# Attention: a burst of values placed between a unit's transposes and the next scores

## The diff under test

In the body of TensorE's loop, the block that issues the scores of unit n + LEAD moves behind the block that issues the burst. The order at the steps with n % 4 == 1 was transposes, scores, burst and is transposes, burst, scores. At the other steps, and on all other engines, nothing differs; no instruction is added or taken away.

```diff
             def body(b, first=False, last=False):
                 for n in range(UB):
                     transpose_probs(b, n)
-                    if n + LEAD < UB:
-                        score(b, n + LEAD)
-                    elif not last:
-                        score(b + 1, n + LEAD - UB)
                     if n % QUAD == 1:
+
                         g = n // QUAD - 1
                         if g >= 0:
                             weigh_values(b, g)
                         elif not first:
                             weigh_values(b - 1, GB - 1)
+                    if n + LEAD < UB:
+                        score(b, n + LEAD)
+                    elif not last:
+                        score(b + 1, n + LEAD - UB)
```

## What the kernel has to compute

```python
# attention, once for each of B = 8 batches, N = 512 tokens, H = 16 heads, DH = 64
xn = layernorm(x, g_in)
q = (xn @ Wq).reshape(b, n, H, DH).transpose(0, 2, 1, 3) * scale
kv = xn @ Wkv
k, v = (kv[..., :DH], kv[..., DH:])          # one k and v for all heads
k = jnp.concatenate([nk, k], axis=1)         # a null key and value in front
v = jnp.concatenate([nv, v], axis=1)
sim = jnp.einsum('bhid,bjd->bhij', q, k) + bias
sim = jnp.where(causal_mask, neg, sim)
sim = jnp.where(mask_p[:, None, None, :], sim, neg)
attn = jax.nn.softmax(sim, axis=-1)
out = jnp.einsum('bhij,bjd->bhid', attn, v)
out = out.transpose(0, 2, 1, 3).reshape(b, n, INNER)
out = layernorm(out @ Wo, g_out)
# x = x + out; behind it a mixture of 8 experts (2 picked per token) and a shared expert
```

## Baseline

| what | before |
|---|---|
| device time, median of 3 runs | 1724.18 us (1720.36 to 1724.95) |
| profiled execution, its own time | 1718.5 us |
| its span in the profile | 1716.8 us |
| TensorE (PE) busy | 1605.2 us, 94% |
| VectorE (DVE) busy | 974.8 us, 57% |
| ScalarE (ACT) busy | 715.4 us, 42% |
| GpSimd (POOL) busy | 750.7 us, 44% |
| matmuls for scores, first pass / second pass (line 919) | 220.8 us / 185.2 us, 640 each |
| transposes of probabilities (line 931) | 234.9 us, 1280 |
| matmuls of the bursts (line 951) | 168.5 us, 2560 |
| mean granted TensorE clock | 0.971 of full |

### Its profile

How to read it: one execution, slowest core, us unless ns; L and a number is a source line. 1 busy time by engine, 2 the same in 40 slices (tenths; PEclk the granted TensorE clock), 3 DMA queues, 4 the chain that set the end, 5 groups by cost and what they waited for, 6 DMA issues and landing times. The chain is left out here.

```text
span 1716.8 us, 36642 instructions
## 1 busy us (share of the span) xinstructions
PE 1605.2 (94%) x10364; PEld 1352.7 (79%) x10365; DVE 974.8 (57%) x2954; ACT 715.4 (42%) x1823; POOL 750.7 (44%) x1305
## 2 busy tenths in 40 slices
PE   6899987999999999996999988989999999899998
PEld 4777866988898898895888867768777788688886
DVE  5444526877787787775555557523333433366564
ACT  3222325776686777773222222134333343311221
POOL 1000235787686687784555551432222222133222
PEclk9999998999999999998999988899999999899999
DMA  6676658786686686766444440053475433246333
GB/s 234 221 235 226 219 196 249 212 240 199 193 234 197 190 237 200 213 209 185 157 154 147 151 178 27 13 211 107 175 296 194 155 109 108 88 136 208 98 110 111
DMA packets 172363, 301.34 MB, mean 176 GB/s; under 512 B 16658, under 2 KB 64322, under 8 KB 170196
## 3 DMA queue, kind: packets, MB, share of 16 engines
q1 hardware_dynamic: 141922, 234.81, 42.7%
q0 software_dynamic: 11200, 35.73, 7.1%
q10 hardware_dynamic: 19122, 29.52, 5.0%
HBM read 186.99 MB, written 113.00 MB: 175 GB/s over the span
## 5 line engine op out<-in xcount | busy, mean ns | idle before, releaser
L798 DVE CUSTOM_DVE_ANT_0 scores<-psum,resident 128x514 f32<-128x514 f32 (+3 forms) x512 | 246.0, 490 | 96.7 <-issue 96.4
L872 ACT ACTIVATE probs<-scores,lowest 128x514 f32<-128x514 f32 (+3 forms) x512 | 283.6, 557 | 29.5 <-DVE lowest L798 24.2
L770 POOL TENSOR_SCALAR probs<-probs,rsums 128x512 f32<-128x512 f32 (+3 forms) x512 | 264.4, 527 | 0.0
L919 PE MATMUL psum<-keys,queries 128*128 (+4 forms) x640 | 220.8, 353 | 27.4 <-DMA queries_and_ones<-q_hi_d 16.8
L931 PE MATMUL psum<-ident,probs 128*128 128x128 f32 x1280 | 234.9, 283 | 1.3 <-POOL probs L770 1.2
L919 PE MATMUL psum<-keys_lo_and_mask,queries_and_ones 128*128 (+4 forms) x640 | 185.2, 298 | 0.0
L931 PEld LDWEIGHTS psum<-ident,probs 128*128 128x128 f32 x1280 | 152.1, 142 | 27.6 <-POOL probs L770 18.4
L951 PE MATMUL psum<-probsT,v_now 128*64 128x128 f32 x2560 | 168.5, 278 | 0.9 <-DVE probsT L813 0.9
L919 PEld LDWEIGHTS psum<-keys,queries 128*128 128x128 f32 x640 | 127.3, 199 | 34.7 <-issue 18.1
L951 PEld LDWEIGHTS psum<-probsT,v_now 128*64 128x64 f32 x2560 | 137.7, 137 | 14.7 <-issue 2.2
L881 ACT ACTIVATE probsT<-psum 128x512 f32<-128x512 f32 (+2 forms) x192 | 94.1, 490 | 114.6 <-PE psum L931 102.5
(11 more groups left out here) (246 smaller groups left out, 3742.1 us busy)
## 6 DMA issues: line engine op xcount, KB each, us to landing
ys_d<-y_out ACTq DMA_DIRECT2D x71, 256.0 KB, 2.0
q_hi_d<-q_hi SPq DMA_DIRECT2D x64, 256.0 KB, 2.5
q_lo_d<-q_lo SPq DMA_DIRECT2D x64, 256.0 KB, 2.8
queries<-q_hi_d SPq DMA_DIRECT2D x64, 256.0 KB, 3.7
queries<-q_lo_d SPq DMA_DIRECT2D x64, 256.0 KB, 4.2
queries_and_ones<-q_hi_d SPq DMA_DIRECT2D x64, 256.0 KB, 4.4
oT_d<-o_out SPq DMA_DIRECT2D x64, 256.0 KB, 2.3
o_in<-oT_d SPq DMA_DIRECT2D x32, 512.0 KB, 4.0
```

The source lines that it names most:

```text
L770: pool.tensor_scalar(out=row, in0=row, scalar1=rsums[:, n % RING:n % RING + 1], scalar2=1.0, op0=ALU.mult, op1=ALU.mult).then_inc(probs_sc ...
L798: dve.tensor_tensor_reduce(out=scores[n % 4][:, 0:CK[i]], in0=score_psum(n), in1=bias_of(resident, i, h), scale=1.0, scalar=3.0e38, op0=AL ...
L872: act.activation(probs[n % RING][:, 0:CK[i]], scores[n % 4][:, 0:CK[i]], ACT.Exp, bias=lowest[:, n % 4:n % 4 + 1], scale=-1.0, accum_out=s ...
L919: last = pe.matmul(whole[:, lo:hi], qs[hp % 2][:, n % 2, i * P:(i + 1) * P], ks[:, bass.ds((b % 2) * (AHEAD + S) + lo, hi - lo)], start=(p ...
```

## Timing with the edit

The kernel now needs 0.78% more time.

| what | before | with the change |
|---|---|---|
| device time, median | 1721.11 us (6 runs, 1717.34 to 1724.95) | 1735.38 us (6 runs, 1729.53 to 1737.55) |
| ratio, 95% interval | | 1.0078 [1.0057, 1.0099] |
| span of the profiled execution | 1716.8 us | 1735.8 us |
| attention, start of the first score matmul to that of the last burst matmul | 512.7 us (265.8 to 778.5) | 527.5 us (267.6 to 795.1) |

The kernel is 0.78% slower, some 13 us, and the two profiled executions differ by 14.8 us in attention alone. Their spans differ by 19.0 us: with the change the slowest of the six runs was the profiled one (1737.55 us), before one of the faster (1718.5 us), so the trace has the parts of the cost, and the medians its size. The number of instructions is the same, 36642, and so is TensorE's work.

A forecast was written before the change was run, and what follows sets the result against it. The prediction took TensorE to bound the kernel, busy 97.6 us of a 100 us stretch of attention. Its terms, 13 us and 0 to 2 us, were summed as +11 to +13 us, giving 1735 us, range 1718 to 1749.

The forecast's parts named there:

- The wait for the bank, 64 x 0.2 = 13 us: At the 64 first-half bursts TensorE stands 0.2 us each until VectorE has moved the PSUM bank out: 13 us lost.
- The gaps move, not vanish: Around each burst on TensorE, the 0.35 us before it and idle 0.17 us behind it only change neighbours.
- the rival by which it would vanish (1716 us): Idle 0.17 us between burst and transposes vanishes at 128 bursts: 22 us less, 13 us lost, about 1716 us; faster: chance 0.2.
- whether VectorE would be idle to take them: At the scores moved behind a burst: coming later, they still meet an idle VectorE; no separate size given.
- The second-half bursts, 0 to 2 us: At second-half bursts the last copy of probabilities ends at 602.12, transposes at 602.30; just fits, 0 to 2 us in all.

## Looking back

### Why the prediction was right in its number and wrong in its terms

The prediction said 1735 us, from one term: the first-half bursts (n % 8 = 5), arriving earlier, would each wait 0.2 us for their PSUM bank, 13 us in all, while the gaps around a burst would only move. A burst is the block of 20 matmuls that multiplies four units' probabilities with the values; the bank is the one into which it writes, and VectorE must have moved it out before. The kernel took 1735.38 us (1.0078 [1.0057, 1.0099] of before). The sign and the size held; two of its steps did not, and two effects of opposite sign were missing. That the size held was luck.

**The main cause.** Two losses of like size make up the slower kernel, and one gain takes part of them back. The first is even, 10.2 us in the profiled executions: a burst now stands where its slow edges replace a fast passage between matmuls, 0.028 us, and no longer a slower one, 0.113 to 0.122 us; the bursts' wait for the bank is within it. The second is 7.6 us at batch ends (the last 16 of a batch's 64 steps): a head pair's last scores now stand behind the first-half burst, and they are the signal on which the next loads of queries are issued. Where a batch ends, keys and mask go first in that queue, and the queries land too late: the scores waited for them for 9.09 us over six places, against 3.23 us before. At batch begins (the first 16 steps) 4.7 us came back.

The runs bear this out in part. With only the first-half bursts moved the kernel was 0.48% slower; with only the second-half bursts moved, whose data are always there, it was 1.0000 [0.9984, 1.0017]. With both waits taken away (the bank moved out one step earlier, the keys loaded three head pairs earlier) the new order ran at 0.9991 [0.9977, 1.0004] of the kernel before, and the old order with the same two edits at 0.9978 [0.9960, 0.9996]: of the 0.78 points that the change cost, 0.13 remained, about 2 us. That does not make the waits the whole cause. Between those two kernels the trace still has 8.4 us of even loss, and it is covered by 9.8 us that came back at batch begins.

**The wait for the bank, 64 x 0.2 = 13 us: mis-sized, it was 4.0 us at most.** The step reckoned from the moment at which the scores used to start behind the transposes. But scores follow transposes in 0.028 us and a burst follows them in 0.203 us at best, so most of the 0.2 us passes anyway. With the bank moved out 0.77 us ahead of the burst, the gap was 0.204 us; with the change it was 0.267 us in the mean; 64 x 0.063 = 4.0 us. With the bank moved out early attention took only 2.1 us less.

**"The gaps move, not vanish": wrong, they grew.** The step took the gaps around a burst to be as long in the new order, and read 0.35 us from scores to burst; that distance holds both matmuls of those scores, and from the start of the last of them it was 0.205 us. The idle 0.17 us behind a burst did move ahead of the scores, as forecast, and the rival by which it would vanish (1716 us) fell with that. But a burst has about 0.203 us on either side (start to start), whatever stands there, and it used to replace the slow hand-over from scores to transposes (0.113 to 0.122 us), where it now replaces the fast one from transposes to scores (0.028 us). A head pair took 7.626 us in the new order with both waits taken away and 7.496 us in the old with the same: 64 x 0.130 = 8.3 us. A kernel in which each burst was cut in two around the scores confirmed what a burst's edges cost: 42 us slower in its one run, with 0.205 to 0.211 us ahead of the second part although it waits for no semaphore.

**Not foreseen: the query loads at batch ends**, +7.6 us in attention of the profiled executions. The prediction asked of the moved scores only whether VectorE would be idle to take them, not what else hangs on their semaphore.

**Not foreseen: what comes back at batch begins**, 4.7 us with the change and 9.8 us between the two kernels without waits. There TensorE waits for VectorE, which turns its loop around; in the new order that wait is shorter, and so is the slow stretch behind it. It cancels the 8.3 us that the burst's dearer edges cost in those two kernels, so the 7.6 us expected between them were not measured as device time. Why the turn is shorter is open; it was shorter in all four kernels in which the first-half burst had moved, and there ScalarE branched back 0.35 us ahead of VectorE and not 0.8 to 1.3 us.

**The second-half bursts, 0 to 2 us: right as a time, for another reason.** VectorE's copy of the probabilities ended 0.86 us ahead of the burst in the row read, and from 300 us on a single burst waited for such a copy, for 0.9 us, with the change as before. Their hand-overs cost 5.1 us evenly in the trace, yet the timed runs with only these bursts moved show nothing beyond 3 us either way; on top of the first-half bursts they cost 0.30 of a point, 5 us (1.0078 against 1.0048, intervals that overlap).

The sum of the profiled executions in attention is +10.2 (even) +7.6 (batch ends) -4.7 (batch begins) +1.7 (rest) = 14.8 us. The prediction's own terms, 13 us and 0 to 2 us, come to 13 to 15 us, though it wrote 11 to 13. It added these to a median of 1724.18 us from three runs, which was 1721.11 us over six: the kernel lost 14.3 us on that, and the forecast of 1735 us meets 1735.38 us because a forecast loss that was too small stood on a start that was too high, and because the missing terms made up for the mis-sized one.

### What to carry to other kernels

Before a group of matmuls is moved, list every semaphore that its neighbours raise and who waits on it, the DMA queue included: what was moved back here by one burst was also the signal for the next loads. Read hand-overs from start to start for each pair of kinds, and put a block with costly edges where it breaks the costliest of the others, not the cheapest. And where a loop is turned around on another engine, savings and losses of the engine that waits there need not reach the end: test the parts with the waits taken away, in both orders.

### What the runs showed of the hardware that was not expected

- The time between matmuls goes with their kinds, not only with their lengths: 0.028 us from the last transpose to the first score matmul, 0.113 to 0.122 us from scores to transposes, and 0.203 to 0.211 us into or out of the matmuls with a 64-column weight tile, with or without a semaphore wait between them. All are distances from start to start, with the first matmul's own run in them; what in the engine makes the difference was not tried.
- VectorE stood still for 2.75 to 4.25 us at each turn of its loop, in all eight kernels, while its data were there. At the loop's exit, where it does not go back, it stood for no longer than 0.74 us in the kernel before and 1.32 us in any. In such a stretch (460.3 to 463.9 us of the kernel before) the instruction queue moved 3 packets, 0.02 MB. The Trainium skill, in "Runtime: NRT & Kernel Launch", section "Instruction fetch mechanics", says that a taken branch to a target outside the instructions at hand forces a fetch by DMA before execution goes on. These rows agree with that, but no run isolated it.
- TensorE's granted clock fell to 0.50 (1.2 GHz) behind waits of 2.04 to 2.75 us in the old order without waits, and stayed at 1.00 (2.4 GHz) behind waits of 1.26 to 1.52 us in the new. The length of the wait alone does not tell: with the change it fell to 0.50 from 673.0 us on, behind a wait of 1.56 us, and stayed at 1.00 behind one of 1.67 us at 540.2 us. Three transposes took 0.90 us at the lower level and 0.54 us at the higher. The Trainium skill, in "TensorE: Matmul & The Clock Gate", section "HAM oscillation — how this bites in real kernels", describes a wait in each turn of a loop that makes the next part start cold; the trace of the old order without waits agrees, in all five turns, and that of the new order has the waits and not one such stretch.
